# Issuing the first pass's loads from two queues: slots 0 to 3 from SyncE, slots 4 to 7 from GpSimd

## The chip, the cores and the metric

One Trainium2 chip; the kernel runs on one of its cores. The metric is device time in microseconds (us) of one execution. Before the change the median of 3 runs is 2043.56 us (2043.24 to 2045.97). Engines are named as in the profile: PE is TensorE, DVE VectorE, ACT ScalarE, POOL GpSimd, SP SyncE; PEld are PE's weight loads, and SPq, PEq and POOLq the sequencers of engines, with what they issue.

## The reference, cut to what matters

The input is 8 x 32 images of 512 x 512 float32 (256 images of 1 MB, 268 MB). Each image goes through a four-level 2D wavelet transform with 12-tap filters. At the coarsest level the 42 x 42 coefficients of the low band, and of the three detail bands, are mixed over the 32 channels with a weight of their own for each position. Then the inverse transform is taken.

```
yl, yh = _dwt2(x, _LEVEL)
yl_out = jnp.einsum('bixy,ioxy->boxy', yl, w_yl)
yh_out = yh[:-1] + [jnp.einsum('bicxy,iocxy->bocxy', yh[-1], w_yh)]
return _idwt2(yl_out, yh_out)
```

Only the coarsest coefficients change. So the kernel computes the output as x plus the inverse transform of what mixing changed in them.

## The kernel before, in words

There are three parts, one after the other.

*First pass.* All 256 images are read once, to get 84 x 84 coefficients from each. The tile `x_sb` has 8 slots of one image (1 MB, 8 KB in each of 128 partitions). One round over the slots is a turn, and there are 32 turns. A half is a group of four slots: 0 to 3 (called A) or 4 to 7 (B). For each half, PE runs `h_stage` (64 matmuls of L333 that read the four images, recorded as 128), then `w_stage` of the half before (L357), `turn_stage` (L346) and `last_stage` (L365); ACT and DVE copy between them. `h_stage` begins with a wait for the four loads of its half, and its last matmuls raise `h_done[a]`: the half's four slots may be loaded again. In the first half of each batch of 32 images but the first, PE also turns the finished batch's coefficients (L378).

*Mixing.* `mix` (L420, L425) multiplies by weights that SP loads in chunks (`both<-w_full`, `both<-w_rest`). SP also loads six images early into `work`, which is free by then: two at once, the others as space comes free.

*Second pass.* The images are taken from the last back to the first. PE makes the change of an image (L459, L469), DVE adds it to the image in `x_sb` (L703), SP stores it (L296), and POOL loads the next image into the slot once it is stored (`refill`, L228). The last eight images of the first pass are still in `x_sb`.

What sets the order of the transfers: each engine issues its DMAs in the order of its program, each after its wait. SP's program has the constants (L244), the first turn's eight loads (L248), then a loop over turns (L249 to L253): a wait for `h_done[0]` and the loads of slots 0 to 3, a wait for `h_done[1]` and the loads of slots 4 to 7. Behind the loop come the first three chunks of weights (L258) and two early images (L265), which wait for nothing; the next ones wait for mixing. POOL clears three tiles at the start (L220 to L222) and issues nothing until the second pass.

Of the kernel before, what the change touches and what calls it, by code (L numbers as in the profile page):

```python
# [30 lines left out]
SLOTS = 8  # L31
TURNS = IMAGES // SLOTS
TURNS_BATCH = CHANNELS // SLOTS
GROUP = 4
# [94 lines left out]
def wavelet_mix_kernel(nc, x, w_full, w_rest, consts, out):  # L129
    x_rows = x.rearrange("b i (p r) w -> (b i) p r w", r=ROW_RUN)  # L130
    out_rows = out.rearrange("b i (p r) w -> (b i) p r w", r=ROW_RUN)

    with ExitStack() as ctx:  # L133
        def sb(name, shape):
            return ctx.enter_context(nc.sbuf_tensor(name, shape, F32))
# [4 lines left out]
        def sems(name, n):  # L140
            return [sem(f"{name}{i}") for i in range(n)]

        const = sb("const", [P, CONSTS])
        x_sb = sb("x_sb", [P, SLOTS, ROW_RUN, SIZE])
# [40 lines left out]
        x_loaded = sems("x_loaded", SLOTS)  # L185
        x_reloaded = sems("x_reloaded", SLOTS)
        h_done = sems("h_done", HALVES)
# [30 lines left out]
        @block.gpsimd  # L218
        def _(pool):
            nc.gpsimd.memset(mix_sb[:, FULL], 0.0).then_inc(cleared, 1)  # L220
            nc.gpsimd.memset(pick[:], 0.0).then_inc(cleared, 1)
            nc.gpsimd.memset(spread[:], 0.0).then_inc(cleared, 1)  # L222


            def refill(c, t, first):

                pool.wait_ge(x_stored[c], 16 * (t - (c < EARLY)))
                pool.dma_start(x_sb[:, c], x_rows[first + c]).then_inc(x_reloaded[c], 16)  # L228

            for c in range(SLOTS):  # L230
                if c < EARLY:
                    refill(c, 2, IMAGES - 3 * SLOTS)
                else:
                    refill(c, 1, IMAGES - 2 * SLOTS)
            for c in range(EARLY, SLOTS):
                refill(c, 2, IMAGES - 3 * SLOTS)
            with pool.Fori(3, TURNS) as t:
                first = t * -SLOTS + (IMAGES - SLOTS)
                for c in range(SLOTS):
                    refill(c, t, first)  # L240

        @block.sync
        def _(sp):
            sp.dma_start(const[:], consts).then_inc(const_loaded, 16)  # L244


            for c in range(SLOTS):
                sp.dma_start(x_sb[:, c], x_rows[c]).then_inc(x_loaded[c], 16)  # L248
            with sp.Fori(1, TURNS) as t:  # L249
                for c in range(SLOTS):  # L250
                    if c % GROUP == 0:
                        sp.wait_ge(h_done[c // GROUP], t)
                    sp.dma_start(x_sb[:, c], x_rows[SLOTS * t + c]).then_inc(x_loaded[c], 16)  # L253


            def load_w(c, v, weights):

                sp.dma_start(w_sb[:, c % WBUFS, 0:weights.shape[-1]], weights).then_inc(w_loaded[c % WBUFS], 16)  # L258

            def weights_used(c, v):  # L260

                sp.wait_ge(mixed[c % 2], PARTS // 2 * v + c // 2 + 2)

            def load_early(e):
                sp.dma_start(early[e], x_rows[IMAGES - 2 * SLOTS + e]).then_inc(early_loaded[e], 16)  # L265

            for c in range(WBUFS):
                load_w(c, 0, w_full[c])
            for e in range(free):
                load_early(e)  # L270
            for c in range(WBUFS, PARTS):
                weights_used(c - WBUFS, 0)
                load_w(c, 0, w_full[c])
                sp.wait_ge(m_done, STEPS * BATCH)
                load_early(free + c - WBUFS)
            with sp.Fori(1, FULL) as v:
                for c in range(PARTS):
                    if c < WBUFS:
                        weights_used(c + PARTS - WBUFS, v - 1)
                    else:  # L280
                        weights_used(c - WBUFS, v)
                    load_w(c, v, w_full[PARTS * v + c])
            for e in range(free + WBUFS, EARLY):
                load_early(e)
            for c in range(PARTS):
                if c < WBUFS:
                    weights_used(c + PARTS - WBUFS, FULL - 1)
                else:
                    weights_used(c - WBUFS, FULL)
                load_w(c, FULL, w_rest[c])  # L290

            def store(c, t, first):
                sp.wait_ge(added[1], SLOTS * t + c + 2)
                sp.dma_start(out_rows[first + c], x_sb[:, c]).then_inc(x_stored[c], 16)  # L296

            for c in range(SLOTS):
                store(c, 0, IMAGES - SLOTS)
            for c in range(SLOTS):  # L300
                if c < EARLY:
                    sp.wait_ge(added[1], SLOTS + c + 2)
                    sp.dma_start(out_rows[IMAGES - 2 * SLOTS + c], early[c]).then_inc(early_stored, 16)
                else:
                    store(c, 1, IMAGES - 2 * SLOTS)
            with sp.Fori(2, TURNS) as t:
                first = t * -SLOTS + (IMAGES - SLOTS)
                for c in range(SLOTS):
                    store(c, t, first)
            sp.wait_ge(early_stored, 16 * EARLY)  # L310
            for c in range(SLOTS):
                sp.wait_ge(x_stored[c], 16 * (TURNS - (c < EARLY)))
# [429 lines left out]
```

## Time and profile before

| | |
|---|---|
| median of 3 runs | 2043.56 us |
| the profiled execution | 2043.87 us, its span 2042.1 us, mean granted clock 0.985 |
| busy, share of the span | PE 92%, PEld 46%, DVE 41%, ACT 23%, POOL 6% |
| DMA | 827.16 MB, 405 GB/s over the span |
| first pass | its loads are issued from 1.33 us to about 650 us |
| mixing | from about 680 to about 784 us |
| second pass | from about 789 us to the end |

A row of a timeline has its start, its duration (of the whole merged run of like instructions), engine, line, operation, out<-in, count, and in brackets the idle time of the engine just before and what ended it. A granted clock of 1.00 is 2.4 GHz for PE, 0.50 is 1.2 GHz. Matmul ends are modelled, so a busy PE is not PE at its peak; its starts and waits are what is to be read.

### The profile page before, as it was taken

To read this page: it belongs to the slowest core of one execution; us is meant where nothing else is said; L and a number is where in the kernel's file an instruction comes from. 1 tells how busy PE (TensorE), PEld (TensorE's weight loads), DVE (VectorE), ACT (ScalarE), POOL (GpSimd) and SP (SyncE) were. 2 spreads that over 40 slices of the span, in tenths; PEclk is the share of its full clock that TensorE was granted. 3 is DMA by queue.
4 is the path that set the end of the run, shared out by engine and by line. 5 is a ranking of instruction groups with operands and counts; after the bars stand their busy time and mean duration, and the time that the engine had idled before them with its cause. 6 is when DMAs were issued, how large, how long until landed. Compare 5 with 4: busy or idle time off the path is not lost.

```text
span 2042.1 us, 44418 instructions
## 1 busy us (share of the span) xinstructions
PE 1882.5 (92%) x17580; PEld 943.2 (46%) x17580; DVE 827.2 (41%) x947; ACT 460.0 (23%) x1043; POOL 131.7 (6%) x249
## 2 busy tenths in 40 slices
PE   6999999999999778999999999999999999999996
PEld 3656666666666444444443343343333333334332
DVE  1222222222222354555544444444444444444443
ACT  1222222222222353121121121121121121112110
POOL 0000000000000000011111111111111111111110
PEclk8899999999999799999999999999999999999998
DMA  8999999999999695999999999999999999999998
GB/s 352 365 374 411 422 422 422 422 422 422 422 422 421 262 338 207 387 412 427 427 428 427 427 427 428 427 428 427 428 427 428 427 428 427 428 427 426 422 424 336
DMA packets 114794, 827.16 MB, mean 405 GB/s; under 512 B 12752, under 2 KB 13520, under 8 KB 17488
## 3 DMA queue, kind: packets, MB, share of 16 engines
q1 hardware_dynamic: 79920, 573.01, 67.8%
q0 software_dynamic: 34848, 253.77, 29.7%
q8 instruction: 21, 0.34, 0.1%
q14 instruction: 5, 0.04, 0.0%
HBM read 558.29 MB, written 268.44 MB: 405 GB/s over the span
## 4 chain that ended last, share of the span: by engine, by line
DMA 48%; PE 13%; issue 3%; DVE 2%; DVEq 0%; ACT 0%; POOLq 0%; SPq 0%
DMA out<-x_sb 32%; DMA x_sb<-x 14%; PE ps L469 8%; PE ps L459 2%; DMA both<-w_full 2%; DVE x_sb L703 2%; PE ps L425 1%; PE ps L420 1%; DMA both<-w_rest 0%; PE ps L449 0%; DVEq L715 0%; DVEq L133 0%; POOLq L228 0%; SPq L296 0%; ACT both L593 0%
## 5 line engine op out<-in xcount | busy, mean ns | idle before, releaser
L469 PE MATMUL ps<-spread,const 128*128 128x512 f32 x2048 | 940.0, 602 | 72.5 <-DVE x_sb L703 72.4
L703 DVE TENSOR_TENSOR x_sb<-ps,x_sb 128x1024 f32<-128x1024 f32 x500 | 592.7, 1220 | 626.1 <-DMA x_sb<-x 540.1
L469 PEld LDWEIGHTS ps<-spread,const 128*128 128x128 f32 x2048 | 373.5, 190 | 636.5 <-issue 407.8
L607 ACT COPY spread<-ps 84x512 f32<-84x512 f32 x256 | 148.8, 581 | 928.4 <-PE ps L459 928.0
L333 PE MATMUL ps<-x_sb,const 32*32 32x512 f32 x8192 | 293.9, 608 | 37.6 <-DMA x_sb<-x 31.6
L346 PEld LDWEIGHTS ps<-const,work 128*128 128x128 f32 x2048 | 252.0, 196 | 56.9 <-ACT work L507 42.3
L346 PE MATMUL ps<-const,work 128*128 128x84 f32 x2048 | 260.8, 281 | 3.4 <-ACT work L507 3.4
L459 PE MATMUL ps<-const,pick 128*84 128x512 f32 x512 | 261.3, 592 | 0.7 <-issue 0.7
L228 POOL DMA_DIRECT2D x_sb<-x x242 | 128.1, 529 | 1885.0 <-DMA out<-x_sb 1885.0
L507 ACT COPY work<-ps 128x512 f32<-128x512 f32 x256 | 131.4, 600 | 421.8 <-PE ps L333 421.8
L333 PEld LDWEIGHTS ps<-x_sb,const 32*32 32x32 f32 x8192 | 139.3, 104 | 141.5 <-issue 102.0
L652 DVE COPY work<-ps 128x336 f32<-128x336 f32 x256 | 129.9, 507 | 181.5 <-PE ps L346 181.5
L658 DVE COPY work<-ps 128x336 f32<-128x336 f32 x64 | 32.5, 507 | 325.9 <-PE ps L357 325.9
L459 PEld LDWEIGHTS ps<-const,pick 128*84 128x84 f32 x512 | 77.3, 153 | 121.5 <-issue 121.5
L680 DVE COPY both<-mix_sb 32x448 f32 (+1 forms) x108 | 52.9, 489 | 53.7 <-PE ps L425 50.0
L601 ACT COPY pick<-both 84x84 f32 (+1 forms) x256 | 66.8, 261 | 9.3 <-issue 9.3
L425 PE MATMUL ps<-both 128*32 128x32 f32 x3528 | 46.0, 206 | 24.7 <-DMA both<-w_full 12.7
L425 PEld LDWEIGHTS ps<-both 128*32 128x32 f32 x3528 | 43.8, 118 | 52.4 <-DMA both<-w_full 29.5
L357 PE MATMUL ps<-work,const 128*32 128x336 f32 x512 | 50.6, 468 | 0.6 <-DVE work L652 0.6
L365 PE MATMUL ps<-work,const 128*84 128x336 f32 x128 | 48.0, 458 | 0.6 <-DVE work L658 0.6
L420 PE MATMUL ps<-both,const 128*32 128x448 f32 x252 | 38.9, 623 | 2.8 <-ACT both L553 1.6
L593 ACT COPY both<-ps 84x512 f32 (+3 forms) x48 | 23.0, 529 | 65.5 <-PE ps L449 65.5
(23 smaller groups left out, 246.6 us busy)
## 6 DMA issues: line engine op xcount, KB each, us to landing
x_sb<-x SPq DMA_DIRECT2D x256, 1024.0 KB, 9.9
out<-x_sb SPq DMA_DIRECT2D x250, 1024.0 KB, 25.2
x_sb<-x POOLq DMA_DIRECT2D x242, 1024.0 KB, 11.0
both<-w_full SPq DMA_DIRECT2D x30, 896.0 KB, 6.7
work<-x SPq DMA_DIRECT2D x6, 1024.0 KB, 9.1
out<-work SPq DMA_DIRECT2D x6, 1024.0 KB, 10.1
both<-w_rest SPq DMA_DIRECT2D x6, 224.0 KB, 3.4
const<-consts SPq DMA_DIRECT2D x1, 888.0 KB, 4.5
```

The source lines that it names most:

```text
L228: pool.dma_start(x_sb[:, c], x_rows[first + c]).then_inc(x_reloaded[c], 16)
L333: last = nc.tensor.matmul(ps[to:to + TILE, m], const[part, A3H + TILE * r:A3H + TILE * r + TILE], x_sb[part, GROUP * a + m, r], start=r == ...
L346: last = nc.tensor.matmul(ps[:, 4 + m % 2, ROWS * k:ROWS * k + ROWS], along_h[:, m, P * k:P * k + P], const[:, A4 + ROWS * m:A4 + ROWS * ( ...
L420: nc.tensor.matmul(ps[32 * l:32 * l + 32, a, 0:U * QB], const[:, NEG:NEG + CHANNELS], diag[:, a, l].rearrange("p u n -> p (u n)"), start=T ...
L425: last = nc.tensor.matmul(ps[32 * l:32 * l + 32, a, QB * u:QB * u + QB], w[:, u, l], diag[:, a, l, u], start=False, stop=u == U - 1)
L459: nc.tensor.matmul(ps[0:ROWS, p], pick[:, p], const[:, SW:SW + SIZE], start=True, stop=True).then_inc(s_done[p], 1)
L469: last = nc.tensor.matmul(ps[:, 2 + k], const[:, SH + P * k:SH + P * k + P], spread[:, p], start=True, stop=True)
L507: nc.scalar.copy(along_h[:, m], ps[:, m]).then_inc(h_copied, 1)
L601: nc.scalar.copy(pick[0:ROWS, p], delta[0:ROWS, o]).then_inc(picked[p], 1)
L607: nc.scalar.copy(spread[0:ROWS, p], ps[0:ROWS, p]).then_inc(s_copied[p], 1)
L652: nc.vector.tensor_copy(turned[:, :, m], ps[:, 4 + m % 2, 0:SEGS * ROWS].rearrange("p (k r) -> p k r", k=SEGS),).then_inc(t_copied, 1)
L703: nc.vector.tensor_tensor(part, ps[:, 2 + 2 * half:4 + 2 * half], part, ALU.add).then_inc(added[half], 1)
```

## The change

The loads of slots 4 to 7 in the first pass move from SP's program to POOL's. SP keeps those of slots 0 to 3. Their number, sizes, sources, slots and waits stay as they are; the second pass and mixing are not touched.

```
             nc.gpsimd.memset(spread[:], 0.0).then_inc(cleared, 1)
 
+            for c in range(GROUP, SLOTS):
+                pool.dma_start(x_sb[:, c], x_rows[c]).then_inc(x_loaded[c], 16)
+            with pool.Fori(1, TURNS) as t:
+                pool.wait_ge(h_done[1], t)
+                for c in range(GROUP, SLOTS):
+                    pool.dma_start(x_sb[:, c], x_rows[SLOTS * t + c]).then_inc(x_loaded[c], 16)
+
 
             def refill(c, t, first):
...
-            for c in range(SLOTS):
+            for c in range(GROUP):
                 sp.dma_start(x_sb[:, c], x_rows[c]).then_inc(x_loaded[c], 16)
             with sp.Fori(1, TURNS) as t:
-                for c in range(SLOTS):
-                    if c % GROUP == 0:
-                        sp.wait_ge(h_done[c // GROUP], t)
+                sp.wait_ge(h_done[0], t)
+                for c in range(GROUP):
                     sp.dma_start(x_sb[:, c], x_rows[SLOTS * t + c]).then_inc(x_loaded[c], 16)
```

SP's program before, from its eight first loads into the loop (an ISA row is a wait or an address step; `h_done0` and `h_done1` are the semaphores of the two halves):

```order
L244 DMA const<-consts 128x1776
L248 DMA x_sb<-x 128x2048 x8
L249 UNCONDITIONAL_BRANCH
L253 ISA [waits h_done0]
L253 DMA x_sb<-x 128x2048
```

The same loop's second half before, its end, and what stands behind it:

```order
L253 ISA [waits h_done1]
L253 DMA x_sb<-x 128x2048
L253 ISA
L253 DMA x_sb<-x 128x2048
L253 ISA
L253 DMA x_sb<-x 128x2048
L253 ISA
L253 DMA x_sb<-x 128x2048
L249 REGISTER_ALU
L249 COMPARE_AND_BRANCH
L258 DMA both<-w_full 128x1792 x3
L265 DMA work<-x 128x2048 x2
```

SP's program now, from the constants to the same five loads behind the loop:

```order
L251 DMA const<-consts 128x1776
L255 DMA x_sb<-x 128x2048 x4
L256 UNCONDITIONAL_BRANCH
L259 ISA [waits h_done0]
L259 DMA x_sb<-x 128x2048
...
L259 DMA x_sb<-x 128x2048
L256 REGISTER_ALU
L256 COMPARE_AND_BRANCH
L264 DMA both<-w_full 128x1792 x3
L271 DMA work<-x 128x2048 x2
```

The wait for `h_done1` is gone from SP, so the five loads behind the loop follow the last loads of slots 0 to 3. POOL's program now, from the last clearing to the first refill of the second pass:

```order
L222 MEMSET spread 128x1024
L225 DMA x_sb<-x 128x2048 x4
L226 UNCONDITIONAL_BRANCH
L229 ISA [waits h_done1]
L229 DMA x_sb<-x 128x2048
...
L229 DMA x_sb<-x 128x2048
L226 REGISTER_ALU
L226 COMPARE_AND_BRANCH
L235 DMA x_sb<-x 128x2048 [waits x_stored0]
```

Before, the first refill followed directly on the clearing; now four loads and the loop with its wait stand between them.

## Rows read from the trace of the kernel before

**Rows 1.** Windows, both passes: stretch, length, busy by engine, clock, DMA share, GB/s.
```profile
200.00:640.00 440.00, 427.28 (x7638) 286.82 (x7626) 112.48 (x222) 124.27 (x260) 0.00 (x0) 1.00 1.01 422
870.00:1990.00 1120.00, 1051.34 (x2466) 422.11 (x2465) 543.74 (x460) 209.66 (x544) 119.52 (x226) 1.00 1.01 426
```

**Rows 2.** Timeline of PE, first pass: start, length, line, count, idle before and releaser.
```profile
89.51 4.46 PE L333 MATMUL ps<-x_sb,const 32*32 32x512 f32 x128
98.91 4.46 PE L333 MATMUL ps<-x_sb,const 32*32 32x512 f32 x128
108.78 4.46 PE L333 MATMUL ps<-x_sb,const 32*32 32x512 f32 x128 [0.40 <-DMA x_sb<-x]
113.16 0.77 PE L357 MATMUL ps<-work,const 128*32 128x336 f32 x8
119.82 3.36 PE L333 MATMUL ps<-x_sb,const 32*32 32x512 f32 x93
...
315.22 4.45 PE L333 MATMUL ps<-x_sb,const 32*32 32x512 f32 x128 [0.49 <-DMA x_sb<-x]
325.17 4.45 PE L333 MATMUL ps<-x_sb,const 32*32 32x512 f32 x128 [0.48 <-DMA x_sb<-x]
```

**Rows 3.** Timeline of all engines, the first 45 us.
```profile
0.88 0.39 SPq L244 DMA_DIRECT2D const<-consts  x1
1.33 4.12 SPq L248 DMA_DIRECT2D x_sb<-x  x8
...
3.33 0.95 POOL L222 MEMSET spread<- 128x1024 f32 x1
15.84 6.98 PE L333 MATMUL ps<-x_sb,const 32*32 32x512 f32 x128 [15.84 <-DMA x_sb<-x]
...
23.03 17.10 SPq L253 DMA_DIRECT2D x_sb<-x  x8
```

**Rows 4.** DMA view of the first 16 us: packets moved; issue, KB, us to landing.
```profile
DMA packets 796, 5.73 MB, mean 358 GB/s; under 512 B 80, under 2 KB 80, under 8 KB 208
...
const<-consts SPq DMA_DIRECT2D x1, 888.0 KB, 4.5
```

**Rows 5.** DMA view of 870 to 1990 us: queues with their share; issues.
```profile
q1 hardware_dynamic: 33006, 240.42, 50.8%
q0 software_dynamic: 32513, 236.77, 50.3%
...
out<-x_sb SPq DMA_DIRECT2D x229, 1024.0 KB, 25.2
x_sb<-x POOLq DMA_DIRECT2D x226, 1024.0 KB, 11.0
```

**Rows 6.** Timeline of PE: three stops in the first pass, and the halves around them.
```profile
49.24 1.09 PE L346 MATMUL ps<-const,work 128*128 128x84 f32 x8 [1.34 <-ACT work L507]
...
53.47 3.34 PE L333 MATMUL ps<-x_sb,const 32*32 32x512 f32 x88
58.88 3.88 PE L333 MATMUL ps<-x_sb,const 32*32 32x512 f32 x40 [2.06 <-issue]
...
70.70 4.46 PE L333 MATMUL ps<-x_sb,const 32*32 32x512 f32 x128
...
125.38 1.90 PE L333 MATMUL ps<-x_sb,const 32*32 32x512 f32 x35 [2.19 <-issue]
...
135.39 4.47 PE L333 MATMUL ps<-x_sb,const 32*32 32x512 f32 x128
```

**Rows 7.** Windows of PE around two of these stops: length, busy, clock, DMA share, GB/s.
```profile
48.00:50.00 2.00, 0.76 (x7) 1.00 1.05 356
...
66.00:68.00 2.00, 2.00 (x8) 0.50 1.05 442
```

**Rows 8.** DMA view of 650 to 660 us: issues, KB each, us to landing.
```profile
both<-w_full SPq DMA_DIRECT2D x3, 896.0 KB, 16.8
work<-x SPq DMA_DIRECT2D x2, 1024.0 KB, 21.5
```

## The prediction

> **What bounds the kernel now.** I read the windows first. Between 200 and 640 us, the body of the first pass, the DMA engines are busy without a break at 422 GB/s, with the TensorE clock at its upper level, 1.00 [rows 1]. So this stretch ends when its bytes are in. The PE timeline says by how little: a half (four images) costs PE 9.40 us when nothing holds it (89.51 to 98.91), but halves start 9.95 us apart (315.22 to 325.17), each after a wait of 0.48 or 0.49 us for a load [rows 2]. 4 x 1.049 MB at 422 GB/s is 9.94 us: the same number. PE has only half a microsecond per half in hand, so whatever DMA misses comes back at 0.5 us per half or not at all, and in a stretch bound by DMA an idle DMA engine is lost time. Only at the two ends, where PE stands and waits for one particular half, does the order of the bytes count as well as their rate.
>
> I call a half A (slots 0 to 3) or B (slots 4 to 7), with its turn: A0, B0 ... A31, B31. PE takes them strictly in this order, and a half's slots are loaded again once its 64 matmuls of L333 are done, 4.38 us after they start (108.78 to 113.16) [rows 2].
>
> **The change part by part.** *The loads as such.* Number, size and waits of the loads stay: 256 DMAs of 1 MB, A's on h_done0, B's on h_done1. POOL does nothing else in the first pass, so nothing is delayed behind its new waits. The DMA issues that leave SP were hidden behind transfers, so removing them gains nothing. What changes is who is served first. One queue serves A before B; two queues are served side by side. The second pass shows this: loads from POOL's queue and stores from SP's have 50.3% and 50.8% of the engines, and a load lands 11.0 us after its issue while a store takes 25.2 [rows 5]. Served in order of issue, the load would stand behind those stores. I therefore take equal shares, 211 GB/s each while both hold work. That was seen with loads against stores; the bounds for loads against loads are SP all first or POOL all first.
>
> The Trainium skill says the same of two queues ("DMA: Bandwidth & Descriptors", Queues, rings and completion order): an engine goes round the queues that hold work. The trace's equal shares agree.
>
> *Start, +8.7 us.* Before: 5.73 MB have moved by 16.00 [rows 4], the constants and A0 are 0.909 + 4.194 = 5.10 MB, so A0's last byte moved 0.63 MB / 422 = 1.5 us earlier, at 14.5. PE starts at 15.84 [rows 3]: 1.3 us from last byte to start. The flow then began at 14.5 - 5.10 MB/422 = 2.4, 1.5 us after the first issue at 0.88 [rows 3]; the constants were through at 4.55. After: POOL first clears its three tiles (the last ends at 3.33 + 0.95 = 4.28 [rows 3]); with the same 1.5 us, an estimate, B0 flows from 5.8. By then A0 has moved 1.25 us x 422 = 0.53 MB. The other 3.67 MB go at 211 GB/s: 17.4 us, to 23.2; PE starts at 24.5, 8.7 later. This is not caught up. A0 and B0 now land together, A1 is issued only 7.2 us after A0's start (15.84 to 23.03 [rows 3]), and in between the engines have nothing to move. Bounds: 0 if SP's queue goes first; 9.9 if POOL's does (4.194 MB / 422).
>
> *Middle, +2.4 us.* From a half's last byte to the flow of its reload pass 1.3 + 4.4 + 0.2 (22.82 to 23.03 [rows 3]) + 1.5 = 7.4 us. In one queue the other half has its full 9.95 us of work left when one lands: 2.55 us of reserve. With equal shares, if R is left at one landing, 9.95 - (R - 7.4) is left at the next; halves evenly spaced mean R = (9.95 + 7.4)/2 = 8.7 and a reserve of 1.3. The first half of a batch takes PE 11.04 us (108.78 to 119.82) instead of 9.40 [rows 2], 1.64 more: covered by 2.55, not by 1.3. 7 batch changes x 0.34 = 2.4 us. Bounds 0 (the lateness lands on a half with more left) and 7 x 1.64 = 11.
>
> *The rate, 0.* Loads alone ran at 422, the mix of two queues at 426 [rows 1]. No row has loads from two queues. 64 x 9.95 = 637 us of loading, so 426 would save 6 us; a loss as large is the other bound. I take 422, since it is the row of loads only, in the same direction.
>
> Here the skill has a rule that speaks against any gain (same page, Rules for kernel authors): spreading DMAs over issuing engines does not help bandwidth, it only saves issue time. By it this term is 0, by the 426 of the second pass it is -6 us.
>
> *End, +7.4 us.* SP's program goes on behind its loop with three loads of 896 KB for the mixing and two of 1 MB [rows 8], which wait for nothing: 2.75 + 2.10 = 4.85 MB, 11.5 us at full rate. Before, they stand behind B31 in the one queue. After, B31 is POOL's, and SP, done after A31, issues them a half earlier: they share the engines with B31. When A31's last byte is in, B31 has R = 8.7 us of work left; at half rate that is 17.4 us (SP's 11.5 last that long) instead of 9.95. PE gets B31 7.4 us later and has nothing else to do; that these weights come sooner helps nobody, since mixing needs B31's coefficients. Bounds: 0 (POOL first) to 11.5 (SP first).
>
> *The clock after that wait, +4.9 us.* PE now waits 17.4 - 9.4 = 8.0 us before B31. In the first pass, PE stood for 2.06 us before 58.88 and then ran at 0.50, the level of 1.2 GHz; after 1.34 us before 49.24 it stayed at 1.00 [rows 6, 7]. The half of 53.47 took 17.23 us, that of 119.82, with a stop of 2.19 us, 15.57 [rows 2, 6]: without stop and 9.40 they lost 5.8 and 4.0. I take their mean; bounds 0 and 5.8. At the start PE's first half runs beside the same gaps as before: 0.
>
> *Sum.* 8.7 + 2.4 + 7.4 + 4.9 = 23.4 us on the profiled execution's 2043.87 (a span of 2042.1 and 1.8 around it, which stays): 2067. The median of the runs, 2043.56, is 0.3 below it. The second pass begins on the same data in the same slots and shifts as a whole.
>
> **The rivals.** *Waits of 2 us in the middle, too.* If the shares are not equal (55 to 45, say), landings come in pairs, and the half after a batch change waits longer. From the point where such a wait reaches about 2 us, the clock falls each time: 7 batch changes x (4.0 to 5.8) = 28 to 41 us beside the start and end: 2080 to 2108. For it: the reserve of 1.3 is below the 1.64. Against: evenly spaced halves miss by 0.34 only.
>
> *SP's and POOL's loads go in order of issue after all,* and the change does nothing: each half is asked for at the same moment as before, the engines work through it in that order, start and end cost 0, and the time is 2044. For it: the bytes are the same. Against: the 11.0 beside 25.2.
>
> *Faster.* Two queues of loads keep the engines at 426, -6 us, and nothing is delayed: 2038. This decides as soon as start, end and clock together cost under 6 us, so it needs SP's loads of A0 to be nearly through before POOL's come into the flow, and B31 served before the weights. For it: 426 was reached for 1120 us with two queues [rows 1]. Against: POOL is ready at 4.28, when A0 has hardly begun.
>
> **How the numbers follow.** The forecast, 2067, has 0.65, with its own range of 2055 (rate of 426, clock kept or the middle at 0) to 2077 (middle at 11). Waits in the middle have 0.14, no change 0.10, faster 0.10; the last 0.01 is a small slowdown. The range for 8 in 10 goes down to 2043, which takes in the case of no change and leaves out the last, and up to 2088, into the first rival; about 2 in 10 stay outside. Within 0.2% means 4 us here, about what a measurement of this kernel can tell from none. Faster 0.10; same 0.09, since a part of the third case falls outside 4 us; slower 0.81.
>
> **What would show it.** The first L333 near 24.5 instead of 15.84 (start right; at 16, wrong); the engines empty from about 25 to 32; halves in the middle still 9.95 apart on the mean, at 422; the start of B31 some 17 us after that of A31 and the clock at 0.50 behind it; POOL's loads landing as late as SP's. The forecast is wrong if A0 lands first and alone, if the middle moves at 426 or with gaps, or if B31 comes 10 us after A31.

## The result and the profile after

The change made the kernel slower: 2072.71 us (median of 6 runs, 2062.41 to 2077.09) against 2040.74 before in the same comparison; ratio 1.0148, interval [1.0122, 1.0175]. In a later comparison it was 1.0130 [1.0095, 1.0165]. The forecast was 2067, slower. The profiled execution took 2072.09 us, 28.2 more than that of before.

Windows of the kernel after, columns as in [rows 1]:

```profile
200.00:640.00 440.00, 420.83 (x7420) 279.85 (x7403) 109.14 (x215) 119.80 (x251) 44.57 (x84) 0.98 0.99 410
870.00:1990.00 1120.00, 1053.66 (x2476) 424.45 (x2475) 545.97 (x461) 210.73 (x546) 117.97 (x223) 1.00 1.01 425
```

The second pass is as it was, 425 beside 426 GB/s [rows 1]. The first pass fell from 422 to 410, and its clock is no longer 1.00.

The beginning, from the timelines of PE, POOL and SP (compare [rows 3]):

```profile
4.23 2.23 POOL L225 DMA_DIRECT2D x_sb<-x  x4
22.86 7.11 PE L339 MATMUL ps<-x_sb,const 32*32 32x512 f32 x128 [22.86 <-DMA x_sb<-x]
30.26 26.26 SPq L259 DMA_DIRECT2D x_sb<-x  x8
38.83 6.20 PE L339 MATMUL ps<-x_sb,const 32*32 32x512 f32 x128
```

PE starts at 22.86 instead of 15.84. The DMA view of two stretches, 7 to 8 us and then 8 to 21, shows the queues (packets, MB, share of the engines):

```profile
q1 hardware_dynamic: 67, 0.42, 99.4%
...
q0 software_dynamic: 369, 2.76, 50.6%
q1 hardware_dynamic: 368, 2.75, 50.5%
```

Up to 8 us only SP's queue moves anything, although POOL issued at 4.23; from then on the shares are equal. PE's windows show what follows (length, busy, clock, DMA share, GB/s):

```profile
24.00:28.00 4.00, 4.00 (x85) 1.00 0.12 49
28.00:30.00 2.00, 1.97 (x49) 1.00 0.00 0
```

Both halves are in, and the engines stand still until SP's issue at 30.26.

One of the stops in the middle, PE's timeline with SP's and POOL's issues:

```profile
239.88 4.46 PE L339 MATMUL ps<-x_sb,const 32*32 32x512 f32 x128
244.53 1.91 SPq L259 DMA_DIRECT2D x_sb<-x  x4
251.86 7.06 PE L339 MATMUL ps<-x_sb,const 32*32 32x512 f32 x128 [2.51 <-DMA x_sb<-x]
259.60 1.72 POOL L229 DMA_DIRECT2D x_sb<-x  x3 [21.46 <-PE ps L339]
261.58 0.53 POOL L229 DMA_DIRECT2D x_sb<-x  x1 [0.26 <-issue]
263.86 4.46 PE L339 MATMUL ps<-x_sb,const 32*32 32x512 f32 x128
```

And the windows beside it:

```profile
251.00:252.00 1.00, 0.14 (x16) 0.50 0.97 410
...
256.00:257.00 1.00, 1.00 (x33) 0.50 1.03 434
257.00:258.00 1.00, 1.00 (x35) 0.64 0.65 270
258.00:259.00 1.00, 1.00 (x35) 1.00 0.24 98
259.00:260.00 1.00, 1.00 (x12) 1.00 0.02 8
260.00:261.00 1.00, 1.00 (x9) 1.00 0.29 33
261.00:262.00 1.00, 1.00 (x11) 1.00 0.60 172
```

This shows one way in which the middle loses time. B comes late, PE waits 2.51 us, the clock falls to 0.50, the half's matmuls take 7.06 us instead of 4.45 [rows 2], POOL's reload goes out 0.7 us after they end at 258.9 (251.86 + 7.06), and by then A's load is all but through: between 258 and 262 the engines are busy for 1.15 of 4 us (0.24 + 0.02 + 0.29 + 0.60). Half A comes early and never waits; PE's waits lie on B alone.

The end, the last half before (first line), and the timelines of SP, PE and POOL after:

```profile
663.16 4.46 PE L333 MATMUL ps<-x_sb,const 32*32 32x512 f32 x128 [0.48 <-DMA x_sb<-x]
...
656.49 1.87 SPq L264 DMA_DIRECT2D both<-w_full  x3
658.40 0.94 SPq L271 DMA_DIRECT2D work<-x  x2
667.38 1.72 POOL L229 DMA_DIRECT2D x_sb<-x  x3 [19.40 <-PE ps L339]
671.63 4.46 PE L339 MATMUL ps<-x_sb,const 32*32 32x512 f32 x128
691.14 6.06 PE L339 MATMUL ps<-x_sb,const 32*32 32x512 f32 x128 [10.04 <-DMA x_sb<-x]
```

And the DMA view of 660 to 690 us:

```profile
q1 hardware_dynamic: 1161, 8.01, 64.3%
q0 software_dynamic: 576, 4.19, 33.6%
...
x_sb<-x POOLq DMA_DIRECT2D x4, 1024.0 KB, 15.4
```

The five loads that wait for nothing (the kind of [rows 8]) are out at 656 to 659, POOL's last four follow only at 667.4. SP's queue moves 8.01 MB meanwhile, and the last half starts 19.5 us after the one before; in the kernel before it was 9.9 (653.23 to 663.16).

### The profile page after: what moved, and what is told of

Its sections match the earlier page's. It is cut to its first block, busy times and chain, and to the rows that moved or that the text cites. A ratio compares the mean times of both kernels' runs of the same rounds, so it can differ in the third digit from the quotient of the medians.

```text
span 2069.7 us, 44512 instructions
## 1 busy us (share of the span) xinstructions
PE 1885.8 (91%) x17580; PEld 940.5 (45%) x17580; DVE 827.3 (40%) x947; ACT 460.4 (22%) x1043; POOL 200.1 (10%) x377
## 4 chain that ended last, share of the span: by engine, by line
DMA 48%; PE 12%; issue 3%; DVE 2%; DVEq 0%; ACT 0%; SPq 0%; POOLq 0%
DMA out<-x_sb 32%; DMA x_sb<-x 14%; PE ps L475 8%; DMA both<-w_full 2%; PE ps L465 2%; DVE x_sb L709 2%; PE ps L431 1%; PE ps L426 1%; DMA both<-w_rest 0%; PE ps L455 0%; DVEq L721 0%; DVEq L133 0%; POOLq L235 0%; SPq L302 0%; ACT both L599 0%
## 5 line engine op out<-in xcount | busy, mean ns | idle before, releaser
L339 PE MATMUL ps<-x_sb,const 32*32 32x512 f32 x8192 | 304.8, 634 | 64.3 <-DMA x_sb<-x 61.8
L352 PEld LDWEIGHTS ps<-const,work 128*128 128x128 f32 x2048 | 247.4, 193 | 54.7 <-ACT work L513 40.8
L352 PE MATMUL ps<-const,work 128*128 128x84 f32 x2048 | 256.4, 278 | 2.8 <-ACT work L513 2.8
L235 POOL DMA_DIRECT2D x_sb<-x x242 | 128.5, 531 | 1246.6 <-DMA out<-x_sb 1241.9
L229 POOL DMA_DIRECT2D x_sb<-x x124 | 65.8, 531 | 597.6 <-PE ps L339 585.6
```

The source lines that it names most:

```text
L229: pool.dma_start(x_sb[:, c], x_rows[SLOTS * t + c]).then_inc(x_loaded[c], 16)
L339: last = nc.tensor.matmul(ps[to:to + TILE, m], const[part, A3H + TILE * r:A3H + TILE * r + TILE], x_sb[part, GROUP * a + m, r], start=r == ...
L352: last = nc.tensor.matmul(ps[:, 4 + m % 2, ROWS * k:ROWS * k + ROWS], along_h[:, m, P * k:P * k + P], const[:, A4 + ROWS * m:A4 + ROWS * ( ...
```

## The experiments

All are compared by their ratio to the kernel before, run on the same chip at the same time, since its median lay at 2036 to 2041. From PE's timelines I read four numbers each: start of the first half; time from the 17th half's start to the 63rd's ("middle"; halves 5 to 16 also hold PE's code stops, which differ between executions); gap between the last two halves; and PE's waits for loads before A and before B, summed over the pass without the first.

| kernel | ratio [interval] | first half | middle | last gap | waits A, B |
|---|---|---|---|---|---|
| before | 1 | 15.84 | 457.3 | 9.9 | 9.5, 6.2 |
| b_again | one run | 15.81 | 457.3 | 9.9 | 9.9, 7.2 |
| after | 1.0148 [1.0122, 1.0175] | 22.86 | 472.4 | 19.5 | 0, 39.0 |
| a_again | 1.0130 [1.0095, 1.0165] | 23.06 | 471.0 | 19.6 | 0.6, 39.2 |
| e1_start | 1.0106 [1.0077, 1.0135] | 15.87 | 461.8 | 19.7 | 0, 31.6 |
| e2_end | 1.0091 [1.0063, 1.0118] | 22.96 | 468.3 | 9.4 | 0, 29.0 |
| e3_start_end | 1.0106 [1.0082, 1.0131] | 15.71 | 469.7 | 9.9 | 0.7, 26.9 |
| e4_half_split | 1.0042 [1.0023, 1.0060] | 18.84 | 461.0 | 10.6 | 14.0, 9.8 |
| e5_swapped | 1.0124 [1.0089, 1.0159] | 25.75 | 460.4 | 9.4 | 21.1, 0.5 |
| e6_one_queue_pool | 1.0061 [1.0042, 1.0081] | 17.23 | 466.5 | 10.1 | 14.8, 14.4 |
| e8_late_one_queue | 1.0019 [0.9999, 1.0039] | 15.78 | 459.8 | 9.9 | 14.3, 9.1 |
| e9_act_queue | 1.0034 [1.0014, 1.0055] | 15.78 | 464.5 | 9.4 | 21.6, 5.4 |

**The ends.** e1_start issues the first turn from SP again (with semaphores of their own for slots 4 to 7):

```
+            for c in range(GROUP, SLOTS):
+                sp.dma_start(x_sb[:, c], x_rows[c]).then_inc(x_first[c - GROUP], 16)
```

> The changed kernel (2072.7 us), but the first turn's eight loads all come from SyncE, as before; the loop stays split. The prediction's theory (the lateness of the first half is never caught up): PE starts near 15.9 and the time falls by 7 us, to about 2066. Rival (the late start is paid back at once: in the changed kernel's trace the fourth half is no longer stopped for 2 us with a halved clock behind it, and the fifth half is only 1.3 us later than before): PE starts near 15.9, the 2 us stop and the clock's fall come back, and the time stays at 2070 to 2074.

e2_end holds the weights back:

```
+            for c in range(GROUP, SLOTS):
+                sp.wait_ge(x_loaded[c], 16 * TURNS)
             for c in range(WBUFS):
                 load_w(c, 0, w_full[c])
```

> The changed kernel with one wait more: behind its loop SyncE waits until the last half (slots 4 to 7) has landed, and only then issues the weights and the two early images. Theory (the last half is late because it shares the engines with these 4.85 MB): PE's wait of 10.0 us before the last half falls to about 2, no half clock there, 11 us less: about 2061. Rival (the last half is late because POOL's queue is late in the middle too): the wait stays above 6 us and the time above 2068. If the weights then come too late for mixing, PE waits for them after the pass, up to 5 us.

e3_start_end has both edits.

> Both of the former: first turn's loads from SyncE, and the wait before the weights. What is left over the kernel before (2040.7 us) is the middle. Theory of the prediction (a middle of 2.4 us): about 2043. Rival (the middle costs 11 us or more, by waits for the second half and the clock's falls behind them): 2052 to 2061.

e1 lost the late start, and its ratio fell by 0.0042 (about 8.6 us) from after's and 0.0024 (4.9 us) from a_again's: the theory's 7 us lie within, but e1's interval overlaps with both, so the rival's "nothing" is not excluded. e2 brought 0.0057 or 11.6 us against after, as expected, and 0.0039 or 8 us against a_again; PE's timeline at its end:

```profile
674.18 4.46 PE L341 MATMUL ps<-x_sb,const 32*32 32x512 f32 x128
683.58 4.46 PE L341 MATMUL ps<-x_sb,const 32*32 32x512 f32 x128
```

No wait, no half clock, and the weights issued at 682.50 came in time. e3 did not fall below either. In its profile the middle was nearly as bad as after's, 469.7; so the middle costs far more than 2.4 us, the rival's case, and it differs between executions of like code: e1's was 461.8. But e3 has e1's ratio: on top of e1, the wait of e2 brought nothing that the runs can tell, although the last gap fell from 19.7 to 9.9. Each ratio is known to 5 or 6 us only.

**Two queues, but the halves in order.**

```
+            for c in (2, 3, 6, 7):     # POOL; SyncE has (0, 1, 4, 5)
...
+                    if c % 2 == 0:
+                        pool.wait_ge(h_done[c // GROUP], t)
```

> Two queues again, as many DMAs from each as in the changed kernel, but each half is split: SyncE issues slots 0, 1, 4, 5 and POOL slots 2, 3, 6, 7, both with the waits for half A and then half B, so that both queues hold the halves in the order in which PE takes them. Theory (the cost of the change is the order in which the halves are served): the time comes back to that of the kernel before, 2036 to 2048, and the rate of the middle to 422 GB/s. Rival (loads from POOL's queue, or two queues of loads at once, are slow as such): it stays at 2060 or more, with the middle at 410 GB/s. If two queues carried more, the middle would show 426 and the time 2035.

1.0042: most of the change's cost is gone with as many loads from POOL as in the changed kernel. Some 8 us stay, 3 of them at the start (18.84), and the middle runs at 419 GB/s, neither 422 nor 426. The order of the halves is not all that e4 puts back: POOL issues two loads per half, done 1.8 to 2.0 us behind the matmuls instead of 3.2; the weights follow SP's half of the last loads again; and neither queue ran empty between 200 and 640 us, while in after each of the 43 reloads there met an empty queue. e4 does not tell these apart.

**Swapped queues.**

> The two queues swapped: POOL loads slots 0 to 3 (half A), SyncE slots 4 to 7 (half B); all waits as in the changed kernel. In the changed kernel PE waited for loads only before B. Theory (it is the two queues' sharing: one half comes early and the next late, and which one is settled by the start, so the waits stay with one half; at the end the weights stand behind B in SyncE's own queue): no wait of 10 us before the last half, 11 us less than the changed kernel, a ratio to the kernel before near 1.009; the waits still lie on B. Rival (POOL's queue is late, its issue comes 0.6 us after the matmuls end and takes 2.5 us for four): the waits move to A.

Here the theory's sentence on the waits failed: they moved to A, which is now POOL's. The last gap went to 9.4, as it should. The first half, now behind nearly all of both halves' bytes, started 9.9 us late. The ratio, 1.0124, is above the 1.009 that the theory expected, but its interval just reaches down to that (1.0089).

**POOL's queue alone.** All eight loads in one queue, POOL's, with e2's wait.

> All loads of the first pass from one queue again, but from POOL's; SyncE waits for the last half before the weights. Theory (the order of the halves is what counts): the halves are served in order, the middle runs at 420 to 422 GB/s with waits of about 0.5 us, PE starts 1 to 2 us later than before (POOL is free at 4.28), and the ratio to the kernel before is 1.000 to 1.004. Rival (a load from POOL's queue is slow as such): the middle stays near 410 GB/s and the ratio above 1.008.

Neither expectation holds: 1.0061, 414 GB/s, waits evenly on A and B. The order is kept, yet the middle loses 9.2 us. Its timeline of a half and of POOL's reload:

```profile
301.93 4.45 PE L336 MATMUL ps<-x_sb,const 32*32 32x512 f32 x128 [0.74 <-DMA x_sb<-x]
307.15 0.53 POOL L230 DMA_DIRECT2D x_sb<-x  x1 [7.56 <-PE ps L336]
...
309.26 0.53 POOL L230 DMA_DIRECT2D x_sb<-x  x1 [0.18 <-issue]
```

The matmuls end near 306.4, and POOL's four issues are done 3.4 us later, at 309.8. SP's four in the kernel after (244.53 + 1.91) were done 2.1 us after the 244.3 at which theirs ended.

**Lateness, and a second hardware queue.** e8 lets SP wait for ACT's copies:

```
-                    if c % GROUP == 0:
-                        sp.wait_ge(h_done[c // GROUP], t)
+                    sp.wait_ge(h_copied, SLOTS * t + (c + 1 - SLOTS))
```

> The kernel before, all loads from SyncE's one queue, but issued as late as POOL does: SyncE waits not for a half's matmuls but for ACT's copy of the same number in the half, so the four loads go out about 0.8, 1.4, 2.0 and 2.6 us after the matmuls end (POOL alone: 0.8, 1.5, 2.2, 3.0; SyncE before: 0.1 to 1.3). In e6_one_queue_pool the stretch from the 17th half to the 63rd took 466.5 us instead of 457.3. Theory (POOL's queue is slow as such, lateness is covered by the reserve of 2.5 us): 457 to 458 us, 422 GB/s, a ratio of 0.998 to 1.002. Rival (the lateness of the issue alone costs it): 462 to 467 us, 414 to 417 GB/s and a ratio of 1.004 to 1.008.

e9 has e3's two ends and issues half B from ACT:

```
                         copy_h(a, t, m)
+                        if a == 1 and load:
+                            act.dma_start(x_sb[:, GROUP + m], x_rows[SLOTS * t + SLOTS + GROUP + m],
+                                          ).then_inc(x_loaded[GROUP + m], 16)
```

> e3_start_end with the second half's loads issued by ACT instead of POOL, one behind each of its four copies of that half: two queues, one for each half, as late as POOL's, but both fed as SyncE's is. In e3_start_end the stretch from the 17th half to the 63rd took 469.7 us, waits all on B. Theory (the sharing of the engines between the halves costs the middle): 461 to 470 us, waits on one half only, a ratio near 1.01. Rival (it is POOL's queue alone): 457 to 459 us, a ratio of 0.998 to 1.003. If ACT's copies are held up by the issues, PE's round grows from 9.40 us and the comparison is spoiled.

The windows of e8 and of e9, and e9's two queues in the DMA view of the same stretch:

```profile
200.00:640.00 440.00, 424.60 (x7603) 1.00 1.01 419
```

```profile
200.00:640.00 440.00, 420.89 (x7578) 1.00 1.01 415
```

```profile
q10 hardware_dynamic: 12669, 92.27, 50.9%
q1 hardware_dynamic: 12427, 90.49, 49.9%
```

How late e9's ACT is, from the timelines of PE and ACT:

```profile
317.99 4.45 PE L334 MATMUL ps<-x_sb,const 32*32 32x512 f32 x128
322.63 0.34 ACTq L530 DMA_DIRECT2D x_sb<-x  x1
...
324.23 0.34 ACTq L530 DMA_DIRECT2D x_sb<-x  x1
```

ACT's four issues run from 0.2 to 2.1 us behind the end of the matmuls (322.44), as SP's do; POOL's in after run from 0.7 to 3.2. So e9 is not "as late as POOL's", as was expected: it is two queues, both as prompt as SP's one.

Lateness alone (e8) adds 2.5 us to the middle (between theory and rival), and its ratio cannot be told from 1. A prompt queue per half (e9) adds 7.2, where the theory put it, with the waits mostly on one half again; that half is A, SP's, so the waiting half is neither always B nor always the late queue's. PE's round stayed at 9.40 us.

But e9's ratio, 1.0034 [1.0014, 1.0055], shuts out the theory's 1.01 and lies clear of e3's 1.0106 [1.0082, 1.0131], and the two kernels differ only in who issues B after the first turn, and so how late. With the ends repaired POOL as the second queue costs more, 0.0072 or 15 us, than the split as such, 0.0034 or 7 us. The two profiles show only 5.2 of these 15 in the middle; where the rest lies is open.

POOL's queue alone (e6) adds 9.2 to the middle, 6.7 more than late issues from SP, and its ratio is clear of e8's. The middles are single profiles, e9's and e3's each of the fastest run of its kernel: one prompt queue gave 457.2 or 457.3 four times, but the kernels with POOL and a queue per half scatter by 12 us.

**Before and after once more.**

> The kernel before once more, unchanged, for a second profile of its first 140 us on this chip. In the first profile PE had stops of 2.02, 2.06 and 2.19 us there, each with a halved clock behind it. If these come from the program's code alone, they come again at the same places and the fifth half starts near 70.7; if they differ between executions, it starts up to 9 us earlier and the middle (halves spaced by 9.95 us, 422 GB/s) is the same.

> The changed kernel once more, unchanged, on the chip of the experiments. Its first profile has three parts beside the kernel before: start 7 us late at the first half, the stretch from the 17th half to the 63rd 472.4 us instead of 457.3, and 19.5 us between the last two halves instead of 9.9. Theory (start and end are set by the order of the bytes, the middle by chance of phase): first half at 22.9 and last gap of 19 to 20 again within 0.5, the middle anywhere from 460 to 473, the ratio 1.012 to 1.017. Rival (the first profile was one odd execution): gap or first half differ by more than 2 us.

In b_again the fifth half began at 62.67 instead of 70.70, 8.0 us earlier, with the middle unchanged: the code stops differ between executions, so single profiles can't be compared over the first 190 us by less than that. a_again repeats start, middle and last gap of after, and its ratio is as expected.

**A faster version.** ACT's table load goes ahead of the pass:

```
+            nc.scalar.copy(warm[:], pick[:, 0, 0:4])
```

> The kernel before, with one 4-column ACT copy into a spare tile at its beginning, so that ACT's table load (1.28 us, between the first matmuls and the first copy) is done while PE waits for the first half. The runs show that reloads are issued late where PE stands still near the start, and that this DMA time is lost. If so: PE's stop of 2.0 us before the first L346 falls to 0.7, 1.3 us less or up to 7 where the clock halves behind that stop: 2029 to 2035 beside 2036. Rival: the engines stand idle at the start for the code stops anyway, and the time stays.

The first L346 (here L347) after the first half, in the PE timelines of the kernel before and of e7:

```profile
24.85 7.13 PE L346 MATMUL ps<-const,work 128*128 128x84 f32 x32 [2.02 <-ACT work L507]
...
23.39 3.80 PE L347 MATMUL ps<-const,work 128*128 128x84 f32 x32 [0.68 <-ACT work L510]
```

The stop fell from 2.02 to 0.68 us, and the ratio is 0.9980 [0.9967, 0.9993]: faster than the kernel before by about 4 us, and so than both.

> A version for its own sake: e7_early_table, and of the constants only the third that the first pass needs at once goes ahead of the first images; the other 0.6 MB follow the first turn's loads. The first half lands 0.6 MB / 422 = 1.4 us earlier, near 14.4. If the DMA time lost at the start is what counts, the ratio to the kernel before falls from e7's 0.998 to 0.997; if the stops in PE's code decide there, it stays at 0.998.

0.9993 [0.9977, 1.0009]: the first half started at 14.12, but no gain over the kernel before can be told, nor a difference from e7.

## Why the prediction was right, and where it was not

The direction and the size were right: 23.4 us were forecast; the medians moved by 32.0, the ratios say 26 to 30. The terms were less good than the sum, and that the sum came so near is in part luck: start and clock were put too high, by 1.5 to 1.7 and by 3.3 us, the middle and the end too low, by 11 to 13 and by 2.2. The prediction also named gaps in the middle as a sign that it is wrong; the windows from 257 to 262 us above show them.

*Start, 8.7 forecast.* The first half came 7.0 (22.86) and 7.2 us (23.06) late. Equal shares held, 50.6% to 50.5%. What was off is POOL's start: not 1.5 us from issue to flow, as estimated from SP's, but over 3.5 (issue at 4.23, nothing by 8). Most of that is the engines being busy, not POOL being slow: where they were idle, the first packet came 1.24 us after POOL's issue at 259.60 and 0.97 us after SP's at 30.26, and SP's reloads into busy engines took about 3 us, too (see the middle). The Trainium skill ("DMA: Bandwidth & Descriptors", Specifications) puts the first byte at about 1 us on POOL's path and 0.6 us on SP's; the trace's idle cases are a little longer, and 0.27 us apart. That the late start is not caught up is supported by e1, not settled by it: by the 17th half after is only 3.3 us behind the profile of before (199.25 against 195.93), but 11.9 behind b_again (187.32), so the stops that differ between executions decide this figure.

*Middle, 2.4 forecast: the term that was mis-sized.* It measured 15.1 and 13.7. Two steps failed. The first is the turnaround of 7.4 us, by its last part, the 1.5 us from issue to flow. That was read at the start, with idle engines. With a queue per half, the queue is empty when its reload is issued, and mostly the engines are busy with the other half. The DMA view of after from 245 to 247 us, and from 247 to 248, behind SP's issue at 244.53:

```profile
q0 software_dynamic: 116, 0.84, 101.2%
...
q0 software_dynamic: 46, 0.30, 72.2%
q1 hardware_dynamic: 12, 0.10, 23.3%
```

SP's reload flowed 2.9 us after its issue. Over the 43 reloads of 200 to 640 us the first packet came 2.7 to 3.5 us after SP's issue (median 3.2) and 1.2 to 3.0 after POOL's (median 2.2). With these medians, and POOL's issue at 0.7 instead of 0.2, the turnarounds are 9.1 and 8.6 us, and the same formula leaves a reserve of 0.55 us instead of 1.3: the six batch changes in the stretch then cost 6 x 1.09 = 6.5 us, an estimate. For the one queue e8 points the same way: its issues start 0.6 us later than SP's did before, which the 2.55 us of reserve would have covered, and its middle lost 2.5.

The second step: the reserve was taken as evenly spread over the halves, although the formula beside it (what is left at one landing fixes what is left at the next) has no force that spreads it. The trace has it all on A: waits of 0 before A and 39.0 before B, 10.0 of these before the last half.

The rival with waits of 2 us and the clock's falls in the middle, given 0.14, partly came true: in after, five waits of 1.66 to 2.51 us between the 17th and the 63rd half were followed by a round 1.4 to 2.6 us over 9.40, 8.5 us together, not the 4.0 to 5.8 each that were taken from the code stops; three more waits of 1.70 to 1.73 were followed by none. Before the halves 18 to 63 PE waits 20.8 us for loads instead of 13.6, 7.2 more; with the 8.5 of slow rounds that comes to 15.7 and accounts for the 15.1. e9, two prompt queues, has as much waiting (20.1) and one slow round, of the 17th half. So the waiting comes with the split, on whichever engine issues it. The slow rounds are five in after and a_again, four in e3, three in e2, but one each in e1 and e5, POOL's queue too; what decides their number is open.

*Rate, 0.* A stretch of after that is almost free of stops, by its window:

```profile
500.00:600.00 100.00, 95.78 (x1722) 1.00 1.01 422
```

It ran at the 422 of one queue. The second pass's rate did not carry over to loads alone.

*End, 7.4.* The gap grew by 9.6, and e2 took it away with one wait. POOL's four loads were issued from 667.38 on, and the DMA view of 667.5 to 671 us has one queue only:

```profile
q1 hardware_dynamic: 231, 1.49, 103.3%
```

So nothing of B31 moved before 671, when the weights were already moving: all of its 9.95 us were left, not 8.7, and from then on it had about half of the engines (55.2% from 671 to 680).

*Clock, 4.9.* The clock fell behind the 10 us wait as forecast, but only for about 4 us: the matmuls took 6.06 instead of 4.46 us, 1.6 in all.

The rival "in order of issue after all" is refuted by the shares; the one of a gain by the rate, too.

## What to carry to other kernels

When one engine takes buffers in a fixed order and the transfers are the bottleneck, one queue in that order gives the next buffer all the bandwidth; a second queue gives half of it to the one after. Look behind the moved loop: what follows it in the old queue may be issued earlier and come between, and a wait that cost nothing before can be worth restoring (e2). If a second queue is needed, the two cheapest ways here were to split each buffer over both (e4, 1.0042) and to issue the second half as promptly from ACT, with the ends repaired (e9, 1.0034); neither gained. And take the time from issue to flow from a stretch in which the engines are busy: an idle start understates it for the old queue as for the new.

## What the runs showed of the hardware that was not expected

From issue to the first packet, a reload into an empty queue took 2.7 to 3.5 us from SP and 1.2 to 3.0 from POOL in after between 200 and 640 us, in most cases with the other queue busy; beside ACT's queue in e9 it took SP 1.0 to 2.6. With idle engines it was 0.97 and 1.24. Loads from POOL's queue alone ran at 414 GB/s where SP's ran at 422 (419 when SP issued late, e8), and their issues came 0.70 us apart. PE's clock fell behind five waits of 1.66 to 2.51 us in after, but not behind three of 1.70 to 1.73 there, nor behind one of 2.27 in e9: the length of the wait alone does not decide it. Where the clock fell behind a wait for a load it came back in 3 to 7 us, sooner than the some 10 us behind the code stop of 58.88 [rows 6].
